# Spreading the first head's factors from TensorE, and four smaller moves around two graph attentions

### Which function is being tuned?

```python
h = relu(layernorm(x)); x = x + gat0(h)      # 16 heads of 32 features
h = relu(layernorm(x)); x = x + nucleus(h)   # ends in layernorm(Y) * gamma + beta
h = relu(layernorm(x)); x = x + dot(h)       # one masked attention
h = relu(layernorm(x)); x = x + gat3(h)      # 8 heads of 64 features, then an MLP
# in a graph attention, for each head h:
e = leaky_relu(score1[h, :, None] + score2[h, None, :], 0.2)
attn = softmax(where(adj, e, -inf)); out = attn @ (x @ W)[h]
```

### Which lines change?

It has five parts.

1. In each graph attention, the first head's row of factors is no longer read from DRAM: TensorE multiplies a one-hot column, broadcast to 128 columns, with the rows, in four matmuls into four PSUM banks (`first_c`), and ScalarE's `relu` of the first head reads them there. The sums of degrees go to another bank.
2. ScalarE normalises three tiles ahead instead of two in the prelude.
3. `x1` is filled with `beta` in DRAM towards the end of the first graph attention, and GpSimd adds `x` to it by accumulating DMAs; GpSimd's additions of `beta` in `DotFront` go.
4. `keys` of the third quarter is issued after all tiles are turned.
5. Waits and counts follow.

```diff
+    first_c = core.bank(4, 4) if nb == 2 else core.bank(nb, 4)
+    degree_bank = core.bank(3)
...
-            for u in range(2):
-                sp.dma_start(cb[:, u, :], c_dram[u, :].partition_broadcast(P)).then_inc(c_in[u], 16)
+            sp.dma_start(cb[:, 1, :], c_dram[1, :].partition_broadcast(P)).then_inc(c_in[1], 16)
...
             normalise(1)
+            normalise(2)
             root(1)
             for t in range(T):
-                if t + 2 < T:
-                    normalise(t + 2)
+                if t + 3 < T:
+                    normalise(t + 3)
...
             def head(h, par, before):
-                act.wait_ge(c_in[par], (h - par) * 8 + 16)
+                if before:
+                    act.wait_ge(c_in[par], (h - par) * 8 + 16 * par)
+                else:
+                    act.wait_ge(spread, 1)
+                    if x_dram is None:
+                        act.wait_ge(x_stored, 16 * T)
+                c = cb[:, par] if before else first_c
...
-                    nc.scalar.activation(Wt[:, v], cb[:, par], ACT.Relu, bias=-1.0, scale=g).then_inc(relu_done, 1)
+                    nc.scalar.activation(Wt[:, v], c, ACT.Relu, bias=-1.0, scale=g).then_inc(relu_done, 1)
...
             project(T - 1)
+            pe.wait_ge(c_ready, 1)
             pe.wait_ge(diff_ready, 1)
             pe.wait_ge(v_moved, T)
+            for c in range(IB):
+                last = nc.tensor.matmul(first_c[:, c * BANK:(c + 1) * BANK], m.ident[0:H, 0:1].broadcast_to([H, P]),
+                                        c_rows[0:H, c * BANK:(c + 1) * BANK], start=True, stop=True)
+            last.then_inc(spread, 1)
...
     def load(self, sp):
+        for t in range(T):
+            sp.dma_start(self.x1_dram[t, :, :], self.beta_dram).then_inc(self.begun, 16)
...
-            for t in range(T):
-                sp.wait_ge(x_ready, t + 1)
-                sp.dma_start(x1_dram[t, :, :], X[:, t]).then_inc(x_stored, 16)
-            sp.wait_ge(x_stored, 16 * T)
+            sp.wait_ge(m.x1_stored, 16 * T)
...
-                if t >= KEYS and (t - KEYS) % TC == TC - 1:
+                if t >= KEYS and (t - KEYS) % TC == TC - 1 and t < T:
                     keys((t - KEYS) // TC)
+            for c in (QUARTERS - 2, QUARTERS - 1):
+                keys(c)
...
+            def add_x(t):
+                pool.wait_ge(x_ready, t + 1)
+                pool.dma_start(x1_dram[t, :, :], X[:, t], accum_op=ALU.add).then_inc(m.x1_stored, 16)
+
+            pool.wait_ge(ins.begun, 16 * T)
+            for t in range(TURN - 2):
+                add_x(t)
             for t in range(T - ON_VECTOR):
+                if t + TURN - 2 < T:
+                    add_x(t + TURN - 2)
...
-    def bias_on_gpsimd(self, pool, c):
...
-            front.bias_on_gpsimd(pool, 0)
             add_z(2 * T - 2)
-            pool.wait_ge(front.var2_ready, 4)
-            for c in range(1, QUARTERS):
-                front.bias_on_gpsimd(pool, c)
             add_z(2 * T - 1)
```

More of the change, by code:

```diff
@@ L264, in graph_attention @@
     sums = lambda par, b: core.bank(nb * par + b)
+    first_c = core.bank(4, 4) if nb == 2 else core.bank(nb, 4)
+    degree_bank = core.bank(3)
+    spread = core.sem(f"{tag}_spread")
     shared = nb == 2
@@ L329, in _ @@
                 load_next(sp)
-            sp.wait_ge(c_in[0], 16 * (H // 2))
+            sp.wait_ge(c_in[0], 16 * (H // 2 - 1))
             sp.wait_ge(c_in[1], 16 * (H // 2))
@@ L430, in head @@
                     act.wait_ge(g_ready, h)
+                    act.wait_ge(relu_done, 3 * T)
                     for n in range(MADE):
@@ L570, in head @@
                 if shared and before:
-                    dve.wait_ge(c_in[par], (h - par) * 8 + 16)
+                    dve.wait_ge(c_in[par], (h - par) * 8 + 16 * par)
                     dve.wait_ge(g_ready, h)
@@ L593, in degrees @@
                 dve.wait_ge(deg_done, T)
-                nc.vector.tensor_scalar(m.rdeg[:, :], core.bank(7)[:, 0:T], 1.0, 1e-12, ALU.add, ALU.max).then_inc(deg_moved, 1)
+                nc.vector.tensor_scalar(m.rdeg[:, :], degree_bank[:, 0:T], 1.0, 1e-12, ALU.add, ALU.max).then_inc(deg_moved, 1)
                 dve.wait_ge(deg_moved, 1)
@@ L696, in head @@
                 pe.wait_ge(v_ready, h + 1)
+                if before:
+                    pe.wait_ge(relu_done, 3 * T)
+                    if degree:
+                        pe.wait_ge(deg_moved, 2)
                 for b in range(nb):
@@ L706, in head @@
                         for c in range(2 * jt, min(2 * jt + 2, T)):
-                            accumulate(nc, core.bank(7)[:, c:c + 1],
+                            accumulate(nc, degree_bank[:, c:c + 1],
                                        [(m.adj[:, k, c * P:(c + 1) * P], m.ones[:, 0:1]) for k in range(T)]).then_inc(deg_done, 1)
@@ L715, with __init__ @@
 class MixInputs:
-    def __init__(self, core, m, sems, w_dram, b_dram, w1t_dram, w2_dram, w3_dram):
+    def __init__(self, core, m, sems, w_dram, b_dram, w1t_dram, w2_dram, w3_dram, x1_dram, beta_dram, begun):
         self.w_in, self.fold_in = sems
@@ L724, in __init__ @@
         self.drams = (w_dram, b_dram, w1t_dram, w2_dram, w3_dram)
+        self.x1_dram, self.beta_dram, self.begun = x1_dram, beta_dram, begun
     def load(self, sp):
+        for t in range(T):
+            sp.dma_start(self.x1_dram[t, :, :], self.beta_dram).then_inc(self.begun, 16)
         w_dram, b_dram, w1t_dram, w2_dram, w3_dram = self.drams
@@ L771, in mix_and_nucleus_front @@
     folded, fold_moved = sem("folded"), sem("fold_moved")
-    t_done, ht_ready, mm_done, biased, lo_ready, ex_ready, own_done, x_ready, x_stored = (sem(n) for n in (
-        "turned", "hT", "mixed", "biased", "lo", "exp", "v_chain", "x", "x_stored"))
+    t_done, ht_ready, mm_done, biased, lo_ready, ex_ready, own_done, x_ready = (sem(n) for n in (
+        "turned", "hT", "mixed", "biased", "lo", "exp", "v_chain", "x"))
     var_ready, root_done, nmr_ready, n_ready, nt_done, nt_ready, kq_done, kq_moved = (sem(n) for n in (
@@ L906, in _ @@
                 if n == T - TC:
-                    move_keys(2)
+                    move_keys(QUARTERS - 2)
             move_keys(QUARTERS - 1)
@@ L1036, with __init__ @@
     QUERY = TC + 1
-    def __init__(self, core, m, dead, y_dram, x_dram, gamma_dram, beta_dram, wrow_dram, bv_dram):
+    def __init__(self, core, m, dead, y_dram, x_dram, gamma_dram, wrow_dram, bv_dram):
         self.core, self.nc, self.m = core, core.nc, m
         self.y_dram, self.x_dram = y_dram, x_dram
-        self.rows = (gamma_dram, beta_dram, wrow_dram, bv_dram)
+        self.rows = (gamma_dram, wrow_dram, bv_dram)
         sem = lambda n: core.sem(f"df_{n}")
@@ L1051, in __init__ @@
         self.n2 = core.take(D, m.w)
-        self.beta, self.gamma, self.wrow, self.prod = (x.bitcast(F32) for x in dead.flags)
+        self.spare, self.gamma, self.wrow, self.prod = (x.bitcast(F32) for x in dead.flags)
         small = dead.masked.bitcast(F32)
@@ L1060, in __init__ @@
         self.x_in, self.y_in = ([sem(f"{n}_loaded{c}") for c in range(QUARTERS)] for n in "xy")
-        self.own_done, self.var_ready, self.root_done, self.nmr_ready, self.n1_ready, self.biased, self.out_ready = (
-            sem(n) for n in ("v_chain", "variance", "root", "minus_mean", "normal", "biased", "out_ready"))
+        self.own_done, self.var_ready, self.root_done, self.nmr_ready, self.n1_ready, self.out_ready = (
+            sem(n) for n in ("v_chain", "variance", "root", "minus_mean", "normal", "out_ready"))
         self.var2_ready, self.root2_done, self.nmr2_ready = (sem(n) for n in ("out_variance", "out_root", "out_minus_mean"))
@@ L1070, in load_rows @@
     def load_rows(self, sp):
-        gamma, beta, wrow, bv = self.rows
-        for dst, src, s in ((self.beta, beta, self.g_in), (self.gamma, gamma, self.g_in), (self.wrow, wrow, self.w_in),
-                            (self.bv, bv, self.w_in)):
+        gamma, wrow, bv = self.rows
+        for dst, src, s in ((self.gamma, gamma, self.g_in), (self.wrow, wrow, self.w_in), (self.bv, bv, self.w_in)):
             sp.dma_start(dst[:, :], src).then_inc(s, 16)
@@ L1114, in output @@
             if t == 0:
-                dve.wait_ge(self.g_in, 32)
+                dve.wait_ge(self.g_in, 16)
             dve.wait_ge(self.n1_ready, t + 1)
             own(nc.vector.tensor_tensor(self.n2[:, :], self.n1[:, t % 4], self.gamma[:, :], ALU.mult))
-            dve.wait_ge(self.biased, t + 1)
+            dve.wait_ge(self.x_in[t // self.TC], 16)
             nc.vector.tensor_tensor(self.Y[:, t], self.n2[:, :], self.x1(t), ALU.add).then_inc(self.out_ready, 1)
@@ L1252, in nucleus_steps @@
 def nucleus_steps(core, m, XA, XS, XF, KQ, adjT, us, xa_dram, xf_dram, y_dram, keys, folds, wv_dram, fold_dram,
-                  x_dram, gamma_dram, beta_dram, bv_dram):
+                  x_dram, gamma_dram, bv_dram):
     nc = core.nc
@@ L1294, in nucleus_steps @@
```

(10 more changed lines are left out.)

### What did one profiled run look like?

How to read it: one execution, slowest core, us unless ns; L and a number is a source line. 1 busy time by engine, 2 the same in 40 slices (tenths; PEclk the granted TensorE clock), 3 DMA queues, 4 the chain that set the end, 5 groups by cost and what they waited for, 6 DMA issues and landing times. The chain is left out here.

```text
span 3470.6 us, 39018 instructions
## 1 busy us (share of the span) xinstructions
PE 3160.1 (91%) x14520; PEld 1313.4 (38%) x14520; DVE 2636.1 (76%) x3660; ACT 2122.2 (61%) x2261; POOL 545.8 (16%) x300
## 2 busy tenths in 40 slices
PE   6899999987799999896999999999999998899988
PEld 2322222243344444442444444444444443222223
DVE  4599999887999999959999999761333333388884
ACT  1577777657899999638999998231111112477762
POOL 1076766530000000000000000110000000111100
PEclk9999999998899999997999999999999999999999
DMA  6100000123222222231111111310111105000101
GB/s 163 37 27 36 24 36 24 60 93 77 51 31 31 31 34 31 31 132 44 31 31 31 31 31 31 106 52 37 46 53 41 46 34 103 26 25 24 67 25 49
DMA packets 120083, 165.79 MB, mean 48 GB/s; under 512 B 38456, under 2 KB 72120, under 8 KB 114808
## 3 DMA queue, kind: packets, MB, share of 16 engines
q1 hardware_dynamic: 77712, 130.52, 10.8%
q0 software_dynamic: 42240, 33.56, 6.8%
HBM read 154.16 MB, written 35.06 MB: 55 GB/s over the span
## 5 line engine op out<-in xcount | busy, mean ns | idle before, releaser
L217 PE MATMUL banks<-arena 128*128 128x512 f32 (+4 forms) x2480 | 911.8, 520 | 44.9 <-ACT arena L2047 11.0
L690 PE MATMUL banks<-arena 128*32 128x512 f32 x7168 | 812.7, 600 | 53.8 <-DVE arena L561 45.1
L1677 DVE SCALAR_TENSOR_TENSOR arena<-arena 128x2048 bf16<-128x2048 f32 x272 | 641.9, 2360 | 1.1
L217 PEld LDWEIGHTS banks<-arena 128*128 128x128 f32 (+3 forms) x2480 | 399.1, 176 | 507.3 <-issue 466.2
L1801 ACT ACTIVATE arena<-arena 128x2048 uint8<-128x2048 f32 x240 | 480.6, 2003 | 113.1 <-DVE arena L1695 74.5
L1806 ACT ACTIVATE arena<-arena 128x2048 int8<-128x2048 f32 x240 | 479.1, 1996 | 0.0
L1511 PE MATMUL banks<-arena 128*128 128x512 f32 x1024 | 448.3, 596 | 21.7 <-ACT arena L1821 21.7
L425 ACT ACTIVATE banks<-arena 128x1024 f32<-128x1024 f32 x330 | 369.1, 1119 | 123.8 <-DVE arena L561 120.2
L690 PEld LDWEIGHTS banks<-arena 128*32 128x32 f32 x7168 | 207.3, 110 | 624.4 <-issue 387.7
L1462 PE MATMUL banks<-arena 128*128 128x512 bf16 (+1 forms) x1280 | 421.2, 476 | 0.0
L561 DVE SCALAR_TENSOR_TENSOR arena<-banks,arena 128x1024 f32<-128x1024 f32 x330 | 388.0, 1217 | 12.7 <-PE banks L690 0.7
(11 more groups left out here) (181 smaller groups left out, 2727.2 us busy)
## 6 DMA issues: line engine op xcount, KB each, us to landing
arena<-adjT POOLq DMA_DIRECT2D x48, 512.0 KB, 14.2
arena<-c SPq DMA_DIRECT2D x24, 1024.0 KB, 4.6
arena<-adjT SPq DMA_DIRECT2D x16, 1024.0 KB, 6.5
arena<-adj SPq DMA_DIRECT2D x16, 1024.0 KB, 5.1
arena<-x SPq DMA_DIRECT2D x12, 1024.0 KB, 9.7
x<-arena SPq DMA_DIRECT2D x32, 256.0 KB, 2.0
y<-arena POOLq DMA_DIRECT2D x32, 256.0 KB, 4.0
arena<-L_U SPq DMA_DIRECT2D x4, 1024.0 KB, 9.4
```

What stands on the lines that cost most here:

```text
L217: last = nc.tensor.matmul(out, lhsT, rhs, start=(n == 0), stop=(n == len(pairs) - 1))
L690: last = nc.tensor.matmul(sums(par, b)[i * Q:(i + 1) * Q, :], Vs[:, par, jt, b * Q:(b + 1) * Q], tile_[:, i * BANK:(i + 1) * BANK], start= ...
L1677: return own.put(nc.vector.scalar_tensor_tensor(masked[:, :], Es[u][:, :], tables[u][:, PLUS, h:h + 1], Es[u][:, :], ALU.is_gt, ALU.mult, ...
```

### What were the times without the change?

| | us |
|---|---|
| median of three runs | 3463.24 (3462.8 to 3469.1) |
| the profiled execution's own time | 3472.36 |
| its span | 3470.6 |
| TensorE matmul busy | 3160.1 (91% of the span) |
| VectorE busy | 2636.1 (76%) |
| ScalarE busy | 2122.2 (61%) |
| GpSimd busy | 545.8 (16%) |
| mean granted TensorE clock | 0.97 of full |

### Did it help?

Faster: a run takes 0.55% less time than it did.

The kernel with the change takes 3446.26 us (median of 5 runs, 3444.82 to 3450.53); the kernel before, beside it, takes 3463.65 us. The ratio is 0.9945 with a 95% interval of 0.9931 to 0.9959, which is 14 to 24 us faster.

A forecast was written before the change was run, and what follows sets the result against it. TensorE was taken to pace both preludes, waiting once per tile for ScalarE. Savings of 13 (second prelude), 10 (first), 1 (spread) and 1 (keys) sum to 25 us: 3463 - 25 = 3438 us, range 3424 to 3452 us.

The forecast's parts named there:

- The main cause: Both preludes: TensorE idles 1.39 us per tile behind ScalarE's order; normalising three tiles ahead gives a period of 3.87 us.
- The preludes: The preludes of both graph attentions: 10 us saved in the first and 13 us in the second.
- the last quarter of `x`: First prelude: 3 us taken off the 13 us saving, since the steps may then wait for this load.
- the nine steps: First prelude, unhidden steps after 45.70 us: 13 us saved, less 3, giving 10 us.
- The thirteen steps: Second prelude, 2908.90 to 2986.37 us, 77.5 us: ten unhidden steps save 1.4 to 1.6 us each, 13 us net.
- the early steps: Second prelude, where VectorE prepares weights: one or two us taken off the 14 to 16 us saving.
- the sum of the other parts: Outside the look-ahead: spread 1 us and reordered keys 1 us gained; beta additions and accumulating stores 0.
- The spread of the first head's factors: First relu of each graph attention: four matmuls take most of the 1.67 us wait they replace; 0.5 us gained in each.
- The reordered keys: Issuing the third quarter's keys after all tiles are turned may give 1 us.
- The part with `x1`: GpSimd's beta additions and accumulating stores run beside busy TensorE and VectorE: 0 us.
- strongest way to a slower kernel: Mixing: x1 fills queue before mixing weights, accumulating stores precede GpSimd's tile work; 35 us lost, 3473 us; slower chance 0.04.

The follow-up runs named there:

- the second trace of the kernel before: The kernel before, run and traced again with no edit: 3471.83 us against 3470.85 us, ratio 1.0006; trace span 3470.0 us.

### Why was the prediction right, and where it was off?

The forecast was 25 us saved, to 3438 us. Measured are 17.4 us between the medians, to 3446.26 us, or 14 to 24 us by the interval of the ratio. The mechanism that carries the gain was right; part of the closeness of the sum is luck, as two of its terms were off in opposite ways.

**The main cause was seen and is shown.** The forecast was that both preludes are paced by TensorE, which waits in each step because ScalarE normalises the next tile only after moving out values that TensorE has just made, and that normalising three tiles ahead ends this. With that edit of three lines alone on the kernel before, the kernel took 3442.5 us against 3470.85 us, 20 to 31 us less. With everything of the change but that edit it took 3471.78 us against 3467.32 us: no gain at all. In the traces the wait of 1.39 us ahead of the transposes is gone past the first tiles, and a step takes 3.87 us in place of 5.48 (on ScalarE's timeline the moves at 72.87 and 76.75 us, against 80.67 and 86.15 us before).

**The preludes were sized too small, 23 us.** The traces show 13.7 + 14.0 = 27.7 us. The forecast took 3 us off in the first graph attention, in case the last quarter of `x` became the limit. It did not, and the nine steps gave 13.4 us: VectorE's statistics of that quarter start at 50.41 us after the change, 53.90 us before, right behind the copy ahead of them, with no wait for the load in either trace. For the second graph attention 13 us were forecast and 13.97 came, but not where they were forecast. The thirteen steps that the sum went by fell from 77.5 to 67.3 us, which is 10.2 us. One or two were taken off for the early steps, where VectorE prepares the weights; there one step took 12.46 us in place of 7.56, which is 4.9 us, with a wait of 3.15 us of TensorE for VectorE in it. Another 2.1 us came ahead of the thirteen steps and 1.7 us behind them, which the forecast did not count; that the two misses cancel is luck.

**The step that failed is the sum of the other parts: 2 us gained were forecast, and they cost about 3.5 us.** All parts but the look-ahead made the kernel slower, by a ratio of 1.001 (1.0001 to 1.0019). The spread of the first head's factors was forecast at 0.5 us gained in each graph attention; alone it gave a ratio of 1.0009 (1.0000 to 1.0018), 0 to 6 us lost. It had been costed from the wait for the load, 1.67 us in the first graph attention, with the matmuls taking only "most of that". They take 3.67 us, after TensorE has stood idle 0.78 us for the last move of values, and the first relu comes 4.44 us behind the start of that move. With the load it came 3.04 us behind in the first graph attention and 1.06 us in the second, where it had followed ScalarE's own work with no wait: there was nothing to remove there, and the forecast had no row of that place.

The reordered keys were forecast at 1 us and read at 0.9 us, as mixing took 112.23 us with them and without the accumulating stores, against 113.12 us before.

The lost time at the first relu mostly returns by the second head, which is why a loss of 1.40 + 3.38 us at two relus doesn't show in full. In the first graph attention what returns is TensorE's clock. From the last values to the second head the traces took 46.41 us before at a granted clock of 0.85, and 45.75 us after at 0.93; with the load in place of the spread, and the look-ahead in both, one trace took 46.31 us at 0.85 and another 44.85 us at 0.92. At a like clock the spread therefore costs 0.9 us there. These are the stage before and after; each row has its length, the engines' busy time and instructions, the granted clock, the DMA share and GB/s.

```profile
123.86:170.27 46.41, 37.77 (x482) 13.38 (x482) 34.25 (x18) 33.27 (x19) 3.38 (x5) 0.85 0.11 44
110.16:155.91 45.75, 38.76 (x489) 14.51 (x490) 34.26 (x18) 32.72 (x20) 3.38 (x5) 0.93 0.06 22
```

In the second graph attention the way back is GpSimd's gather of the first two heads' values. These rows are GpSimd's timeline of the kernel before.

```profile
3003.03 1.93 POOL L340 TENSOR_TENSOR arena<-arena 128x1024 f32<-128x1024 f32 x1 [97.97 <-ACT arena L411]
3004.91 2.73 POOL L342 COPY arena<-arena 128x512 f32<-128x512 f32 x1
3007.60 3.98 POOL L340 TENSOR_TENSOR arena<-arena 128x1024 f32<-128x1024 f32 x1
```

And these are the same rows after the change.

```profile
2974.84 1.93 POOL L345 TENSOR_TENSOR arena<-arena 128x1024 f32<-128x1024 f32 x1 [83.96 <-ACT arena L417]
2976.72 0.62 POOL L347 COPY arena<-arena 128x512 f32<-128x512 f32 x1
2977.30 1.93 POOL L345 TENSOR_TENSOR arena<-arena 128x1024 f32<-128x1024 f32 x1
```

Before, VectorE started on the first head at 3004.86 us, while GpSimd was gathering, and GpSimd's copy took 2.73 us in place of 0.62; TensorE waited 6.10 us for it. After, VectorE started at 2980.03 us, behind both gathers. The look-ahead is not what does it: with the spread alone on the kernel before, VectorE started at 3007.41 us, behind both gathers, and GpSimd's two copies took 0.62 and 0.61 us. In the second trace of the kernel before the copy took 2.73 us again. No run delayed the relu without the spread, so that the delay is what frees GpSimd is read from the order of the rows.

**The part with `x1`, filled with `beta` and added to by GpSimd's stores, was forecast at 0 and is near 0, but as a balance.** The whole change took 3446.84 us with plain stores in its place, against 3446.26 us. In the traces of the two it costs 4.1 us in mixing and gives 2.3 us at the nucleus layer's end; 1.7 of the 4.1 us are matmuls that ran at half TensorE's clock in the one trace and not in the other. In mixing GpSimd is busy 43.10 us, not 31.25: 16 stores of about 0.87 us come ahead of its share of each tile. VectorE is busy 4.1 us longer there for the same 133 instructions. The view by lines, VectorE in mixing, says on which; each row ends with busy time, mean ns of one, and idle time before. The kernel before:

```profile
L928 DVE SCALAR_TENSOR_TENSOR arena<-arena 128x512 f32<-128x512 f32 x16 | 16.5, 1029 | 0.0
L931 DVE SCALAR_TENSOR_TENSOR arena<-arena 128x512 f32<-128x512 f32 x16 | 14.7, 917 | 0.6
```

After:

```profile
L961 DVE SCALAR_TENSOR_TENSOR arena<-arena 128x512 f32<-128x512 f32 x16 | 18.4, 1147 | 0.0
L964 DVE SCALAR_TENSOR_TENSOR arena<-arena 128x512 f32<-128x512 f32 x16 | 16.9, 1057 | 0.6
```

Only the operations with two inputs in SBUF grew, and not the copies out of PSUM (687 ns in both). The last section shows why.

**Why the traces say 27.6 us and the medians 17.4.** The runs of one kernel differ with TensorE's mean granted clock. Those of the kernel before took 3472.3 us on average at 0.970 (7 runs) and 3464.6 us at 0.973 (12 runs); an estimate from TensorE's 3160 us of busy time gives 9.8 us for that step of the clock. The trace of before ran at 0.970, that of after at 0.972, so by the same estimate some 6.5 us of the 27.6 are clock. The five timed runs of the kernel before beside the whole change lie low, with a median of 3463.65 us, and so make the gain look small. At like clocks the look-ahead alone saves 27 us (3472.3 to 3445.2 at 0.970, 3467.7 to 3440.2 at 0.972) and the whole change 23 to 26 us. What gives one execution a lower clock than the next is not shown, nor in which stage the short runs of the kernel before save their time, as both of its traces are long ones. The forecast's strongest way to a slower kernel, fills and accumulating stores that hold up mixing by 35 us, had the right place and over eight times the size.

### What carries over to other kernels?

When the pacing engine waits in every step for a short operation of a mostly idle one, read that engine's program order before anything else: here `normalise` stood behind a move that waited for the very engine it was to feed, and putting it one tile further ahead, at no cost in buffers, was worth all of a change of some hundred lines. Before a load is replaced by matmuls, ask where both start: the way through DRAM began 4.2 us before the last values were moved (119.66 against 123.86 us), hidden behind the last product, while the matmuls queued behind that product and its move and began 0.74 us after its start. And try the parts of a change one at a time: here one part carried everything and the part it was named for gave nothing.

### What did the runs show of the hardware?

A VectorE operation with two inputs in SBUF and a GpSimd operation hold each other up. These rows are VectorE's and then GpSimd's in mixing, after the change.

```profile
719.16 1.54 DVE L961 SCALAR_TENSOR_TENSOR arena<-arena 128x512 f32<-128x512 f32 x1
720.74 1.87 DVE L964 SCALAR_TENSOR_TENSOR arena<-arena 128x512 f32<-128x512 f32 x1
```

```profile
719.00 1.16 POOL L889 TENSOR_TENSOR arena<-arena 128x512 bf16<-128x512 f32 x1 [3.97 <-ACT arena L898]
720.10 0.87 POOL L876 DMA_DIRECT2D x<-arena  x1
720.71 1.33 POOL L887 TENSOR_TENSOR arena<-arena 128x512 f32<-128x512 f32 x1
```

GpSimd's second operation starts at 720.71 us, just ahead of VectorE's at 720.74, and ends at 722.04; VectorE's ends 0.57 us later and took 1.87 us, where the shortest of its kind take 0.7. In the kernel before the same operation at 734.02 us met one of GpSimd that had begun at 733.39 us, and took 1.41 us. The Trainium skill, page "SBUF — State Buffer", section "SBUF: two separate sides", says that a VectorE operation with two SBUF inputs and a GpSimd operation that reads SBUF share a port pair as an exclusive lock: the one that starts first has it for the whole instruction. The traces agree that the two don't overlap in their work: in this stage 14 of VectorE's operations at these two lines took over 1.3 us, and each ends 0.55 to 0.57 us behind a GpSimd operation, while the copies from PSUM kept their 687 ns. In 13 of the 14 GpSimd had started first; in one VectorE started 0.11 us ahead (739.78 and 739.89 us) and still ended second.

TensorE's granted clock fell to 0.5, that is 1.2 of its 2.4 GHz, for a few microseconds at the start of mixing in the whole change's trace, behind waits of 1.21 and 1.35 us, and not behind the same waits in the trace of the change without the spread: eight transposes took 1.85 and 1.06 us, eight matmuls 5.30 and 3.70 us. So two traces of nearly the same program can differ by 3.3 us in a stage which no edit touched, and a difference of a few microseconds between single traces isn't yet an effect.
